# List values stored by pixel, and queries and keys stored by part, in a fused metaformer layer with token selection

**Profiler page.** The page is one execution under the profiler, slowest core; times in us unless marked ns, Lnnn a source line. Parts: engine busy times, 40 slices in busy tenths (PEclk is TensorE's granted clock), DMA queues, the critical chain, the costliest instruction groups (busy, mean ns, idle before and its releaser), DMA issues. The chain is left out here.

```text
span 10125.2 us, 151677 instructions
## 1 busy us (share of the span) xinstructions
PE 7078.9 (70%) x44262; PEld 4618.3 (46%) x44262; DVE 6360.0 (63%) x14744; ACT 4943.1 (49%) x9025; POOL 2163.6 (21%) x2069
## 2 busy tenths in 40 slices
PE   4677776777777777777777777777776446666665
PEld 4444444444444444444444444444423436556665
DVE  5666767666677776666666666666765883333332
ACT  5455554554455555555555545444543882233333
POOL 1122222212112211222222222221210221222221
PEclk8677777777777777777777777777776765777775
DMA  5444444444444444444444444444423655587778
GB/s 157 114 113 114 117 118 118 115 121 125 108 107 111 117 115 107 107 107 109 116 111 124 115 119 116 126 114 107 109 79 90 205 185 161 202 310 302 307 306 310
DMA packets 1243729, 1472.34 MB, mean 145 GB/s; under 512 B 483227, under 2 KB 1044638, under 8 KB 1238710
## 3 DMA queue, kind: packets, MB, share of 16 engines
q1 hardware_dynamic: 874518, 938.57, 30.6%
q0 software_dynamic: 77360, 205.50, 9.4%
q10 hardware_dynamic: 291056, 318.54, 9.2%
HBM read 872.39 MB, written 793.38 MB: 165 GB/s over the span
## 5 line engine op out<-in xcount | busy, mean ns | idle before, releaser
L551 ACT ACTIVATE pmem<-pair 128x768 f32<-128x768 f32 x1536 | 1210.1, 814 | 1252.7 <-PE pair L1094 1137.8
L870 DVE TENSOR_REDUCE mx<-pair 128x1 f32<-128x768 f32 x1536 | 1420.4, 952 | 500.1 <-PE pair L1064 382.0
L503 ACT ACTIVATE XT<-XT,Bn,A 110x128 f32<-110x128 f32 x3520 | 1502.7, 490 | 121.8 <-issue 83.4
L1064 PE MATMUL pair<-kmem,qmem 96*128 96x384 bf16 x3072 | 1077.4, 448 | 590.1 <-DVE mx L870 382.7
L957 PE MATMUL bank<-K,XR 128*110 128x128 f32 x3520 | 1032.5, 293 | 373.6 <-DMA XR<-in_x 350.0
L958 PE MATMUL bank<-WGc,XR 128*110 128x113 f32 x7040 | 1206.4, 276 | 0.0
L647 DVE BATCH_NORM_STATS2 ST<-XT 110x6 f32<-110x128 f32 x3520 | 746.7, 279 | 606.4 <-ACT XT L486 565.5
L958 PEld LDWEIGHTS bank<-WGc,XR 128*110 128x110 f32 x7040 | 1109.2, 192 | 11.2 <-issue 11.2
L1672 ACT ACTIVATE OT<-bank 128x440 f32<-128x440 f32 x704 | 507.6, 767 | 1015.3 <-PE bank L1784 834.7
L486 ACT ACTIVATE XT<-bank 110x512 f32<-110x512 f32 (+1 forms) x896 | 527.9, 589 | 933.7 <-PE bank L958 931.0
L1094 PE MATMUL pair<-qmem,kmem 99*128 99x384 bf16 x3072 | 916.8, 409 | 46.0 <-ACT pmem L551 29.3
(11 more groups left out here) (278 smaller groups left out, 11418.2 us busy)
## 6 DMA issues: line engine op xcount, KB each, us to landing
table<-current SPq DMA_DIRECT2D x32, 6050.0 KB, 22.1
FT<-table SPq DMA_DIRECT2D x352, 550.0 KB
out<-OT ACTq DMA_DIRECT2D x352, 550.0 KB, 7.7
XR<-in_x SPq DMA_DIRECT2D x864, 220.0 KB, 3.4
current<-XT ACTq DMA_DIRECT2D x96, 1210.0 KB
GR<-glog SPq DMA_DIRECT2D x384, 256.0 KB, 6.8
glog<-PG SPq DMA_DIRECT2D x160, 605.0 KB
current<-XT SPq DMA_DIRECT2D x64, 1210.0 KB
```

What stands on the lines that cost most here:

```text
L503: ins = a_.activation(XT[:, h, :], XT[:, h, :], ACT.Identity, bias=Bn[:, h:h + 1], scale=A1[:, h:h + 1])
L551: a_.activation(PR[n % 4][:, :, :], halves(PS[n % 2]), ACT.Exp).then_inc(S["exp_done"], 1)
L870: v.tensor_reduce(mx[:, n:n + 1], halves(PS[n % 2]), AX.XY, ALU.max).then_inc(S["max_read"], 1)
L1064: ins = t.matmul(PS[n % 2][:, a, 0:HALF], QS[0:KROWS, h, q * 128:(q + 1) * 128], KS[0:KROWS, h, a * HALF:(a + 1) * HALF], start=True, stop ...
```

**Old kernel.**

| what | value |
|---|---|
| median of 3 runs | 10123.11 us (10115.93 to 10126.67) |
| profiled execution, its own time | 10126.76 us |
| span of the profile | 10125.2 us |
| mean granted TensorE clock | 0.745 of full speed |
| TensorE matmul busy | 7078.9 us (70%) |
| VectorE busy | 6360.0 us (63%) |
| ScalarE busy | 4943.1 us (49%) |
| GpSimd busy | 2163.6 us (21%) |

**Task.**

```python
y = conv(layernorm_c(x), conv_w, dilation 5)         # (B, 1, 110, 110)
imp = sigmoid(gelu(batchnorm(y)))
_, idx = top_k(imp.reshape(B, -1), 768)
idx = sort(idx)
tokens = (x * imp).reshape(B, C, H * H).T[idx] + make_pos(H * H, C)[idx]
q, k_, v = split(tokens @ w_qkv.T + b_qkv)           # 8 heads of 16
attn = softmax(einsum(q, k_) / 4)
o = einsum(attn, v) @ w_o.T + b_o
t1 = layernorm(tokens + o)
t2 = layernorm(t1 + relu(t1 @ w1.T + b1) @ w2.T + b2)
xf = xf.at[idx].set(t2)
...
outputs = expert_layer(layernorm_t(x))               # 64 experts, 8 tokens each
```

**Modification.** The values of the list are stored with the six blocks innermost and the pixel row h outside, and so is `bone`, from which they are made; the bytes that TensorE reads (`RHf`) keep their places. The eleven one-hots are made in batches of 4, 4 and 3 in search steps 2 to 4 (before 3, 3, 3 and 2 in steps 2 to 5), TensorE takes them two at a time in slots 14 to 26 (before three at a time in slots 17 to 32), the list is read in step 5 (before 6), and the heads' normalisation on VectorE moves behind the list's work of its step. The three parts of queries and keys go to DRAM in one transfer each, in the order in which they are read back. The copy of the pixel table stays at the start of the max part.

```diff
--- before.py
+++ after.py
@@ -198,11 +198,11 @@
 
 
         RHf = PG[:, :, 0:15].bitcast(BF16)
-        RH = RHf.rearrange("p h (j b) -> p j b h", b=6)
+        RH = RHf.rearrange("p h (j b) -> p h j b", b=6)
         spare = ST[:, :, :].rearrange("p h s -> p (h s)")
         steps = spare[:, 0:7 * H // 2].bitcast(BF16).rearrange("p (m h) -> p m h", m=7)
         arb = spare[:, 7 * H // 2:4 * H].bitcast(BF16)
-        bone = moments[:, :, :].rearrange("p a h -> p (a h)").bitcast(BF16).rearrange("p (b h) -> p b h", b=6)
+        bone = moments[:, :, :].rearrange("p a h -> p (a h)").bitcast(BF16).rearrange("p (h b) -> p h b", b=6)
         iota = sb("iota", [H, 128, 2], BF16)
         amem = sb("amem", [128, 1536])
         aoh = [amem[0:H, 768 * i:768 * i + 64 * AR].bitcast(BF16).rearrange("p (n a) -> p n a", a=AR) for i in range(2)]
@@ -303,7 +303,7 @@
         TAPS_IN_SLOT = 3
         ROWS_IN_MAX = 40
         SEARCH_AT = {3 + 5 * i: i for i in range(SEARCH)}
-        LIST_AT = {17: (0, 3), 22: (3, 6), 27: (6, 9), 32: (9, NA)}
+        LIST_AT = {14: (0, 2), 16: (2, 4), 19: (4, 6), 21: (6, 8), 24: (8, 10), 26: (10, NA)}
         ROWS_IN_EXP = 28
         REST = ROWS_IN_MAX + ROWS_IN_EXP
         TURN1_AT, WO_AT, TURN2_AT, QK_AT, V_AT, TURN3_AT, H_AT, W2_AT, TURN4_AT, LG_AT = 1, 2, 4, 5, 7, 8, 10, 12, 20, 22
@@ -455,13 +455,14 @@
                     for n, parts in enumerate((QP, KP)):
                         pool.wait_ge(S["qk_split"], at(kl, 2, n + 1))
                         hold(pool, outer["pool_held"])
-                        pool.dma_start(scr["parts"][n, :, :, :], parts).then_inc(S[f"parts_out{n}"], 16)
+                        for part in range(3):
+                            pool.dma_start(scr["parts"][n, part, :, :, :].rearrange("d h n -> h d n"), parts[:, part, :]
+                                           ).then_inc(S[f"parts_out{n}"], 16)
                     for n, (dst, order) in enumerate(((QS, (0, 0, 1, 1, 0, 2)), (KS, (0, 1, 0, 1, 2, 0)))):
-                        pool.wait_ge(S[f"parts_out{n}"], at(kl, 16, 16))
+                        pool.wait_ge(S[f"parts_out{n}"], at(kl, 48, 48))
                         hold(pool, outer["pool_held"])
                         for g, part in enumerate(order):
-                            pool.dma_start(dst[g * HD:(g + 1) * HD, :, :],
-                                           scr["parts"][n, :, part, :].rearrange("(h d) n -> d h n", d=HD)
+                            pool.dma_start(dst[g * HD:(g + 1) * HD, :, :], scr["parts"][n, part, :, :, :]
                                            ).then_inc(S["heads_in"], 16)
 
             rounds(pool, one)
@@ -747,15 +748,16 @@
                 def list_steps():
                     link(v.tensor_tensor(steps[:, 0:7, :], bc(ar[:, :], [H, 7, H], 1),
                                          bc(K[0:H, C_RAMP:C_RAMP + 7], [H, 7, H], 2), ALU.is_ge))
-                    step(v.tensor_tensor(bone[:, :, :], steps[:, 0:6, :], steps[:, 1:7, :], ALU.subtract))
+                    step(v.tensor_tensor(bone, steps[:, 0:6, :].rearrange("p m h -> p h m"),
+                                         steps[:, 1:7, :].rearrange("p m h -> p h m"), ALU.subtract))
                     link(v.tensor_reduce(t0[:, :], steps[:, 1:6, :].rearrange("p m h -> p h m"), AX.X, ALU.add))
                     link(v.scalar_tensor_tensor(arb[:, :], t0[:, :], -128.0, ar[:, :], ALU.mult, ALU.add))
 
                 def list_values():
-                    step(v.tensor_scalar(RH[:, 0, :, :], bone[:, :, :], K[0:H, C_W:C_W + 1], None, ALU.mult))
-                    step(v.tensor_tensor(RH[:, 1, :, :], bone[:, :, :], bc(K[0:H, C_HROW:C_HROW + H], [H, 6, H], 1), ALU.mult))
+                    step(v.tensor_scalar(RH[:, :, 0, :], bone, K[0:H, C_W:C_W + 1], None, ALU.mult))
+                    step(v.tensor_tensor(RH[:, :, 1, :], bone, bc(K[0:H, C_HROW:C_HROW + H], [H, H, 6], 2), ALU.mult))
                     for j in range(3):
-                        step(v.tensor_tensor(RH[:, 2 + j, :, :], bone[:, :, :], bc(sp3[:, j, :], [H, 6, H], 1), ALU.mult))
+                        step(v.tensor_tensor(RH[:, :, 2 + j, :], bone, bc(sp3[:, j, :], [H, H, 6], 2), ALU.mult))
                     own.wait()
                     dve.sem_inc(S["ranks_ready"], 1)
 
@@ -876,8 +878,6 @@
                     max_parts(1)
                     max_turned(1)
                 for i in range(SEARCH):
-                    if ka is not None and i in (3, 6):
-                        heads_out(i // 3 - 1)
                     if kd is not None:
                         compare(i)
                     if kl is not None:
@@ -885,14 +885,15 @@
                             list_steps()
                         if i == 1:
                             list_values()
-                        if 2 <= i < 6:
-                            one_hots(3 * (i - 2), min(3 * (i - 2) + 3, NA))
-                        if i == 6:
+                        if 2 <= i < 5:
+                            one_hots(4 * (i - 2), min(4 * (i - 2) + 4, NA))
+                        if i == 5:
                             read_list()
+                    if ka is not None and i in (3, 6, 8):
+                        heads_out((3, 6, 8).index(i))
                     if kd is not None:
                         narrow(i)
                 if ka is not None:
-                    heads_out(2)
                     heads_out(3)
                 for g in range(GROUPS):
                     if kl is not None and g == 0:
@@ -1848,7 +1849,7 @@
     io = {n: nc.dram_tensor("in_" + n, a.shape, F32, kind="ExternalInput").ap() for n, a in arrays.items()}
     io["out"] = nc.dram_tensor("out", (B, C, NPIX), F32, kind="ExternalOutput").ap()
     scr = {
-        "parts": nc.dram_tensor("parts", (2, C, 3, KTOK), BF16, kind="Internal").ap(),
+        "parts": nc.dram_tensor("parts", (2, 3, HD, NH, KTOK), BF16, kind="Internal").ap(),
         "current": nc.dram_tensor("current", (2 * NPIX, C), F32, kind="Internal").ap(),
         "table": nc.dram_tensor("table", (B * ROWS, C), F32, kind="Internal").ap(),
         "glog": nc.dram_tensor("glog", (B // 2, ROWS, 2, E), F32, kind="Internal").ap(),
```

**After the run.** New time over old: 0.9328, so faster.

The kernel after takes 9438.44 us (median of 8 runs, 9427.47 to 9480.34) against 10122.3 us before (8 runs, 10112.83 to 10141.68). The ratio is 0.9328 with a 95% interval of 0.9314 to 0.9342: 684 us less.

What follows compares the result with a forecast made beforehand. It took the exp part's lockstep, with TensorE waiting for VectorE's counts, as the bound; about 11, 3 and 4 us made 18 us a round, about 560 us over 31 rounds, giving 9565 us, range 9380 to 9780 us.

Steps and rivals of the forecast that it cites:

- The values: Exp part: five list writes fall from 15.9 to about 4 us, `bone` 1 us more; VectorE gains about 11 us a round.
- The rival: Exp part: writes cost by element, staying near 15.9 us; TensorE waits 3 us more a round; near 10220 us; slower 0.04.
- The schedule: Exp part: smaller one-hot batches shorten VectorE's waits for the list and later waits for counts, about 3 us a round.
- The clock: Exp part: fewer gaps raise TensorE's clock from 0.66 towards 0.88; 4 us of 11 counted, since ScalarE then sets the pace.
- The transfers by part: Dense part: storing queries and keys by part changes transfers taken to be off the path, so it gains nothing.

**Why the prediction was right in direction and short in size.**

The forecast was 9565 us, in a range of 9380 to 9780 us, from 18 us a round over 31 rounds; the kernel took 9438.44 us, and each of 29 full rounds lost 22.2 us.

**Main cause.** In the exp part TensorE could not pass a total of the threshold search before VectorE had delivered its counts, and VectorE had put list work ahead of them. TensorE's waits for counts fell from 19.1 to 3.9 us a round. The new layout of the list values alone, with everything else as before, made the kernel 384 us faster (9739.51 us); the new slots, batches and place of the heads' normalisation alone made it 294 us faster (9829.82 us). The two add up to 678 of the 684 us. Storing queries and keys by part alone gave no gain (10133.92 us, ratio 1.0007, 0.9998 to 1.0017).

**The values: right.** The forecast put the five values at about 4 us a round instead of 15.9, and `bone` 1 us up; by their mean lengths they took 3.7 us, and `bone` 0.9 us more. Such a sum counts the stretches twice in which one of these operations overlaps the next: in the traces the five occupy VectorE for 14.2 us a round before and 3.4 us after, so that VectorE gained 9.9 us and not 11. The forecast had that gain nearly all on TensorE's path, and so it was: with the layout alone the wait for counts fell by 10.3 us, from 19.1 to 8.8. The rival, a cost by element and not by stride, is refuted: the same 660 elements went from 3500 to 839 ns when six neighbours were written in a run, and the operation with a scalar, which reads an unbroken `bone` either way and so changes only in how it writes, went from 1800 to 387 ns with the layout alone. The Trainium skill, in "Vector Engine (DVE) Microarchitecture Reference", section 5.2, says that a port keeps its full rate only while its elements come in runs of at least two adjacent 4-byte words that start on an 8-byte boundary; the trace agrees in direction. The dearest written stream that the Trainium skill measures there costs 2.51 ns a column, and here 3500 ns for 660 elements are 5.3 ns each, so the measurement decides, and an estimate by that figure would have been too small.

**The schedule: the step that failed.** The forecast gave smaller batches of one-hots 3 us of waits a round; they and the place of the heads' normalisation, which the change moves with them, were worth twice that in waits and more in all. The schedule alone took 10.1 us off a round (238.4 to 228.3): 5.3 us of waits for counts (19.1 to 13.8), 1.0 us of waits for one-hots, 2.6 us of matmul time and 1.3 us of the max part, each rounded. The lines of TensorE's totals in one exp part of the kernel before show what had been overlooked (start, us busy, in brackets the wait and what ended it):

```profile
4012.99 0.54 PE L978 MATMUL bank<-cnt,K 110*110 110x7 f32 x2 [1.96 <-DVE cnt L707]
...
4035.89 0.54 PE L978 MATMUL bank<-cnt,K 110*110 110x7 f32 x2 [12.14 <-DVE cnt L707]
...
4049.03 0.54 PE L978 MATMUL bank<-cnt,K 110*110 110x7 f32 x2 [2.84 <-DVE cnt L707]
...
4059.45 0.54 PE L978 MATMUL bank<-cnt,K 110*110 110x7 f32 x2 [1.62 <-DVE cnt L707]
...
4069.80 0.53 PE L978 MATMUL bank<-cnt,K 110*110 110x7 f32 x2 [0.84 <-DVE cnt L707]
```

and in one of the kernel after:

```profile
4112.73 0.53 PE L979 MATMUL bank<-cnt,K 110*110 110x7 f32 x2 [1.96 <-DVE cnt L708]
4119.39 0.36 PE L979 MATMUL bank<-cnt,K 110*110 110x7 f32 x2
4125.70 0.36 PE L979 MATMUL bank<-cnt,K 110*110 110x7 f32 x2 [2.21 <-DVE cnt L708]
4135.82 0.40 PE L979 MATMUL bank<-cnt,K 110*110 110x7 f32 x2
```

The 12.14 us are the values: with the new layout alone that wait was 2.1 us in the mean of 28 rounds. The three waits behind them, 5.3 us, have two other origins, which the halves of the schedule tell apart.

- The wait of 2.84 us is the heads' normalisation, which itself waits for TensorE and stood ahead of the comparison. With the normalisation moved alone this wait was 0.1 us, with the slots and batches alone it was still 2.84 us.
- The waits of 1.62 and 0.84 us are the list's. TensorE took one-hots one slot before a total (slot 22 before 23, 27 before 28), so VectorE, waiting for the list to give back a one-hot buffer, began its narrowing and comparing only when TensorE was one slot from needing the counts. With the slots and batches alone both waits were gone, though one of 0.5 us came before a later total; with the normalisation moved alone they were 2.2 and 0.3 us.

Moving the normalisation alone gave 138 us (9986.66 us), the slots and batches alone 118 us (10006.75 us). The forecast priced the list by VectorE's waits for it (15.5 us a round), not by TensorE's short waits for counts, and did not mention the normalisation at all.

**The clock: right in size, only in part by the way forecast.** The forecast gave 4 us a round for matmuls at a higher clock; the exp part's matmuls took 4.8 us less (63.7 to 58.9), the number of matmuls being the same. Its granted clock rose from 0.723 to 0.786 in the mean of 28 rounds, not to the 0.88 of the stretch behind it. The forecast counted no more than 4 us because ScalarE would then set the pace; that is not shown, as ScalarE was busy for 47 of the 65.6 us and TensorE for 58.9. And with the schedule alone the matmuls took 2.6 us less at the same mean clock (0.724). There the list's matmuls had moved into the time at half clock (1.2 GHz): 5.0 of their 6.8 us a round lay in it, against 0.3 of 7.1 us before. So they took about 7 us at either level, and less of the half-clock time was left for the other matmuls, which did run longer at it (a score matmul about 350 ns against 210).

**The transfers by part: right in time, with a shift that was not foreseen.** They removed a wait of TensorE for image rows, 11.1 us a round in the dense part. The dense part stayed at 90 us, since VectorE, in an unbroken chain through the last normalisation and the choice of pixels, gives `sel` at nearly the same moment as before, 64.3 us after the start of the dense part with the transfers alone and 64.0 us before the change: with the transfers alone TensorE's wait for `sel` rose from 0.9 to 12.7 us a round. In the trace before, the longest wait on a load hid a wait for VectorE of the same end.

**The max part** lost 1.3 us a round, which was not forecast. It goes with the place of the heads' normalisation, since moving that alone shows it (61.7 to 60.3 us) and the slots alone do not (61.4). It lies in TensorE's waits for VectorE's maxima, shown here for the kernel before and for the one with the normalisation moved alone, 2500 to 6500 us, 17 rounds:

```profile
PE pair L1064 <- DVE mx L870: 211.9, 328, 4.6
...
PE pair L1063 <- DVE mx L870: 180.6, 326, 2.7
```

The longest of them, before the fifth score tile, stands behind an idle stretch of VectorE for which the profile shows no cause; by what way the normalisation's place bears on it is open.

**What to carry to other kernels.**

Where engines run in lockstep through a chain of small steps, look at what the engine that owes the answer does between two answers, and count every wait of the other engine for it, the short ones too: here the short waits and the matmul time that came back with them were worth 8.9 us a round of the exp part, the one of 12 us 12.6 us. Put work that itself waits for the other engine behind the answer and not ahead of it, and hand over buffers a few slots before the next answer is due. Before pricing a long wait on a load, ask which other engine would end the wait if the load came at once.

**What the runs showed of the hardware.**

A VectorE write of single bf16 elements at a stride of 452 bytes (113 words of 4 bytes) took 5.3 ns an element for an operation of two tensors and 2.7 ns for one with a scalar (1800 ns / 660); with six elements in a run it took 1.27 and 0.59 ns.

TensorE's clock made the same work of an exp part take 59.5 us in one round of the kernel after and 69.8 us in another. The two in full (busy us of each engine, then the mean granted clock, DMA share, GB/s):

```profile
4107.30:4177.10 69.80, 62.80 (x429) 22.56 (x430) 42.84 (x103) 47.17 (x79) 16.51 (x17) 0.71 0.29 71
4327.80:4387.30 59.50, 52.64 (x429) 20.04 (x428) 42.66 (x104) 46.93 (x79) 14.84 (x14) 0.90 0.34 83
```

and stretches of them:

```profile
4117.50:4127.30 9.80, 7.48 (x59) 2.12 (x56) 9.17 (x15) 8.23 (x14) 0.00 (x0) 1.00 0.71 162
4127.80:4158.00 30.20, 30.20 (x209) 12.81 (x208) 19.44 (x50) 16.86 (x28) 2.31 (x2) 0.50 0.10 30
4339.50:4387.30 47.80, 43.62 (x393) 17.77 (x391) 32.49 (x83) 40.88 (x69) 14.84 (x14) 1.00 0.27 68
```

In the slower round a wait of 2.21 us for counts ended at 4125.70, the clock then fell to half, 1.2 GHz, and stayed there for 30 us, through which the profile shows TensorE busy without a gap. In the faster one there was a wait at the same place too,

```profile
4346.35 0.36 PE L979 MATMUL bank<-cnt,K 110*110 110x7 f32 x2 [1.73 <-DVE cnt L708]
```

and the clock stayed at its upper level, 2.4 GHz, to the end of the part. VectorE's and ScalarE's busy times are nearly the same in both, so 10.2 of the 10.3 us are matmul time (62.80 against 52.64 us). The Trainium skill, in "TensorE: Matmul & The Clock Gate", Part 1, names two levels of this gate, half and full, with none between; these stretches, at 0.50 and 1.00, agree. The length of the wait does not decide it: in the round from 3454 us of the same trace the wait at this place was also 1.73 us, the clock fell to half during it, and the exp part took 71.0 us at a mean clock of 0.68. Over the first 28 rounds of the kernel after, the exp part took 58.9 to 71.2 us, and in the kernel before 85.5 to 87.0 us. What decides it is open, and it was not tried whether taking away that last wait of about 2 us keeps the clock up in every round.
